# A gate as three bf16 parts, spread over features by one bf16 product with 24 rows

## The edit

After ScalarE has formed the gate, GpSimd takes three bf16 parts from it (a copy to bf16, the rest by subtraction, and again), and SyncE stores them as 24 rows, `gate_b`. In the second pass a group loads 24 x 512 bf16 instead of 8 x 512 f32, and one bf16 product with `head24`, `head8` three times over, sums and spreads them in PSUM. The setup phase forms `head24` by a copy on VectorE and two transfers from ScalarE's queue.

```diff
+    gate_b = dram("gate_b", [24, EP], BF16)
+        head24 = sb("head24", [24, P], BF16)
 # setup, ScalarE
-                act.wait_ge(spread, 16 * 12)
+                act.wait_ge(head_copied, 1)
+                for j in range(1, 3):
+                    act.dma_start(head24[8 * j:8 * j + 8, :], head24[0:8, :]).then_inc(spread, 16)
+                act.wait_ge(spread, 16 * 14)
 # setup, VectorE
                 v.sem_inc(parts_ready, 1)
+                v.wait_ge(pool_ok, 9)
+                v.tensor_copy(head24[0:8, :], head8[:, :]).then_inc(head_copied, 1)
 # softmax stage
                     gate = buf("gate", [P, SL])
+                    gate_part = buf("gate_part", [P, 3, SL], BF16)
 # softmax stage, SyncE
-                        sp.wait_ge(gate_ready, 1)
-                        sp.dma_start(by_eighth, gate[:, :]).then_inc(gate_put, 16)
+                        for j in range(3):
+                            sp.wait_ge(part_ready, j + 1)
+                            sp.dma_start(gate_b[8 * j:8 * j + 8, :].rearrange("k e -> (k e)").rearrange(
+                                "(p l) -> p l", p=P), gate_part[:, j, :]).then_inc(gate_put, 16)
...
-                        sp.wait_ge(gate_put, 16)
+                        sp.wait_ge(gate_put, 48)
+                if gates:
+                    @block.gpsimd
+                    def _(g):
+                        g.wait_ge(gate_ready, 1)
+                        for j in range(3):
+                            g.tensor_copy(gate_part[:, j, :], gate[:, :]).then_inc(part_ready, 1)
+                            if j < 2:
+                                g.wait_ge(part_ready, j + 1)
+                                g.tensor_tensor(gate[:, :], gate[:, :], gate_part[:, j, :], ALU.subtract
+                                                ).then_inc(part_link, 1)
+                                g.wait_ge(part_link, j + 1)
 # second pass
-            gate = bufs("gate", [8, EG])
+            gate = bufs("gate", [24, EG], BF16)
 # second pass, SyncE
-                    sp.dma_start(gate[h][:, :], gate_d[:, bass.ds(g * EG, EG)]).then_inc(loaded_g[h], 16)
+                    sp.dma_start(gate[h][:, :], gate_b[:, bass.ds(g * EG, EG)]).then_inc(loaded_g[h], 16)
 # second pass, TensorE
-                    pe.matmul(bk(3), head8[:, :], gate[h][:, :], start=True, stop=True).then_inc(gate_spread, 1)
+                    pe.matmul(bk(3), head24[:, :], gate[h][:, :], start=True, stop=True).then_inc(gate_spread, 1)
```

More of the change, by code:

```diff
@@ L262, in bass_gnn @@
             FULL, REST = E // L, E % L
-            mapped, map_set, head_link = sem("mapped"), sem("map_set"), sem("head_link")
+            mapped, map_set, head_link, head_copied = (
+                sem(n) for n in ("mapped", "map_set", "head_link", "head_copied"))
             gates_turned, gates_copied = sem("gates_turned"), sem("gates_copied")
@@ L1383, in softmax_weights @@
                     gate = buf("gate", [P, SL])
-                    gate_loaded, gate_link, gate_ready, gate_put = (
-                        sem(n) for n in ("gate_loaded", "gate_link", "gate_ready", "gate_put"))
+                    gate_part = buf("gate_part", [P, 3, SL], BF16)
+                    gate_loaded, gate_link, gate_ready, gate_put, part_link, part_ready = (
+                        sem(n) for n in ("gate_loaded", "gate_link", "gate_ready", "gate_put", "part_link", "part_ready"))
                 loaded, link, ends_ready, back_ready = (sem(n) for n in ("loaded", "link", "ends_ready", "back_ready"))
```

## The program it belongs to

```python
h = _layer_norm(h, ln1_g, ln1_b)
h_skip = h
...
h_att = jax.nn.elu(agg)                       # agg: [n, 8 heads, 16]
...
gate_feat = h_skip @ W_gself + pm @ W_gneigh + b_gate
gate = jax.nn.sigmoid(gate_feat @ W_gr + b_gr)    # [n, 8]
h_att = h_att * gate[:, :, None]              # each gate times 16 features
h2 = h_att.reshape(n, H * D) @ W_hr + b_hr + h_skip
h2 = _layer_norm(h2, ln2_g, ln2_b)
out = jax.nn.elu(h2 @ W_si + b_si) + h2
```

## Where the time went without the edit

| what | value |
|---|---|
| time, median of 3 | 3928.48 us (3908.74 to 3929.48) |
| profiled execution: its time, its span | 3932.53 us, 3930.8 us |
| busy, whole span | PE 72%, DVE 79%, ACT 67%, POOL 63% |
| second pass, 3040 to 3100 us | PE 59.24 of 60, DVE 52.44, ACT 46.68, POOL 25.67 |

### Profiler output for the unedited kernel

How to read it: one execution, slowest core, us unless ns; L and a number is a source line. 1 busy time by engine, 2 the same in 40 slices (tenths; PEclk the granted TensorE clock), 3 DMA queues, 4 the chain that set the end, 5 groups by cost and what they waited for, 6 DMA issues and landing times. The chain is left out here.

```text
span 3930.8 us, 60955 instructions
## 1 busy us (share of the span) xinstructions
PE 2835.4 (72%) x15479; PEld 1909.1 (49%) x15479; DVE 3107.7 (79%) x7196; ACT 2649.5 (67%) x6247; POOL 2490.2 (63%) x2371
## 2 busy tenths in 40 slices
PE   3777774577888488888888688888838998878200
PEld 2444442355666366555556444444415776766200
DVE  5999996789999699999999589888867886777200
ACT  3989985477888678787787489888855776222000
POOL 4777772577777566666665567666603444777576
PEclk9999997688887799999999799999968999999655
DMA  3777775699887456565565478777746776999311
GB/s 119 258 243 251 246 242 171 197 268 269 287 284 254 158 184 203 188 197 188 197 195 185 163 245 261 260 245 248 251 143 226 262 260 214 390 394 395 128 44 41
DMA packets 396793, 880.16 MB, mean 224 GB/s; under 512 B 97063, under 2 KB 101784, under 8 KB 396640
## 3 DMA queue, kind: packets, MB, share of 16 engines
q1 hardware_dynamic: 336072, 787.90, 58.0%
q0 software_dynamic: 56448, 88.63, 8.9%
q10 hardware_dynamic: 4152, 2.28, 0.3%
HBM read 499.81 MB, written 381.94 MB: 224 GB/s over the span
## 5 line engine op out<-in xcount | busy, mean ns | idle before, releaser
L647 POOL DMA_INDIRECT l_xin<-t_n,l_index x392 | 451.2, 1151 | 230.7 <-issue 133.9
L647 POOL DMA_INDIRECT l_xin<-in_x_dram,l_index x392 | 446.8, 1140 | 167.3 <-issue 107.9
L647 POOL DMA_INDIRECT l_xin<-t_x,l_index x196 | 212.8, 1086 | 184.0 <-DVE l_index L636 137.7
L1611 POOL DMA_INDIRECT row_map<-edge_row,scat_i x196 | 208.4, 1063 | 161.4 <-POOLq L81 93.9
L2383 POOL DMA_INDIRECT l_xin<-t_n,maps_i x196 | 230.0, 1173 | 88.7 <-issue 48.9
L594 POOL TENSOR_TENSOR l2b_small<-l2b_small,half 128x4 f32<-128x4 f32 x98 | 98.5, 1005 | 291.7 <-DVE l2b_small L582 291.7
L1616 POOL DMA_INDIRECT maps_i<-row_map,ends_i x196 | 218.2, 1113 | 70.8 <-issue 65.2
L2392 POOL DMA_INDIRECT out_dram<-l_res,scat_i x196 | 192.9, 984 | 84.7 <-issue 62.1
L2410 ACT ACTIVATE l_nT<-ps 128x1024 f32<-128x1024 f32 x49 | 50.2, 1024 | 235.9 <-PE ps L2437 235.9
L594 POOL TENSOR_TENSOR l1n_small<-l1n_small,half 128x8 f32<-128x8 f32 x98 | 173.1, 1766 | 28.4 <-DVE l1n_small L582 27.1
L812 ACT ACTIVATE l0n_n<-l0n_u,l0n_small 128x128 f32<-128x128 f32 x392 | 156.0, 480 | 31.8 <-DVE l0n_small L716 31.5
(11 more groups left out here) (394 smaller groups left out, 9681.8 us busy)
## 6 DMA issues: line engine op xcount, KB each, us to landing
l0n_x<-in_x_dram SPq DMA_DIRECT2D x49, 512.0 KB, 5.2
hd_e<-l_hT SPq DMA_DIRECT2D x98, 256.0 KB, 4.8
t_x<-l0n_x SPq DMA_DIRECT2D x49, 512.0 KB
t_n<-l0n_n SPq DMA_DIRECT2D x49, 512.0 KB
l0m_x<-in_x_dram SPq DMA_DIRECT2D x49, 512.0 KB, 7.7
t_x<-l0m_x SPq DMA_DIRECT2D x49, 512.0 KB
t_n<-l0m_n SPq DMA_DIRECT2D x49, 512.0 KB
l1n_n<-t_n SPq DMA_DIRECT2D x49, 512.0 KB
```

Source lines behind the costliest of these rows:

```text
L647: g.indirect_dma_start(out=dst[:, w, :], out_offset=None, in_=table, in_offset=bass.IndirectOffsetOnAxis(ap=index[:, w:w + 1], axis=0), bo ...
L1611: g.indirect_dma_start(out=row_map, out_offset=bass.IndirectOffsetOnAxis(ap=scat_i[:, t:t + 1], axis=0), in_=edge_row[:, t:t + 1], in_offs ...
```

## Expected

The prediction took TensorE to set the second pass's pace, with VectorE capping the gain at 38 us; about two thirds, 25 us, less 1.3 for the setup gave about 24 us less: 3905 us, range 3888 to 3926.

## Measured

About level: a run takes 0.27% more time than it did.

The change makes the kernel 1.0027 times as long, with a 95% interval of 1.0016 to 1.0038: about 10.6 us slower (0.0027 x 3915.5; 6 to 15 us). The medians are 3929.33 us for 3915.52 before, 13.8 us apart, which lies in that interval too. About 24 us less had been forecast. The two profiled executions alone would have misled: the one of the change has the shorter span, 3923.0 for 3930.8 us, because the stretch between the setup and the softmax stage, where nothing was changed, happened to take 12 us less. So stages are compared here, and the whole only by its repeated times.

What follows compares the result with a forecast made beforehand.

Steps and rivals of the forecast that it cites:

- TensorE sets the pace of the second pass: Second pass: TensorE, busy 59.2 to 59.5 of 60 us, sets 7.07 us a group, with VectorE close behind.
- the 25 us of gain: Second pass: about two thirds of VectorE's cap of 38 us, about 0.52 us a group.
- The product saves 0.89 us of TensorE's time: Second pass, each group: one bf16 product of 392 ns replaces two records of 639 ns, leaving TensorE 6.1 us.
- VectorE allows 6.3 us a group: Second pass: VectorE's 7.07 x 53.3 / 60 = 6.3 us caps the gain at 0.77 us a group, 38 us over the pass.
- the 7.07 us of the forecast: Second pass: the time for a group of edges before the change, taken as set by TensorE.
- The transfers leave some waits: Second pass: small waits remain and transfers must rise from 0.77 to about 0.85, so about 0.52 us a group.
- GpSimd's steps lie off the path: Softmax stage: five steps, at most some 18 us, end near 2932, before the last weights are stored at 2947.
- The forecast's way to a slower kernel: GpSimd below half speed beside VectorE delays queued stores, transfers keep second pass's pace: about 3940 us; slower by over 0.5%: 0.06.
- The setup: End of the setup phase: two more transfers on ScalarE's queue add about 1.3 us.

## Afterwards

### Why the prediction was wrong

**What the time went to.** The kernel is slower by 0.27% because GpSimd's split of the gate into three parts slows VectorE on the path of the softmax stage, and the shorter product gives almost nothing back. With the split alone added to the kernel before, that stage took 59.5 us for 51.5 and the whole kernel 0.24% more. With the new product alone, without GpSimd's work, the stage took 51.2 us and the whole 1.0005 times as long (0.9988 to 1.0023). The seven profiled kernels with the split have stages of 59.1 to 60.4 us, the four without it 51.2 to 51.6. That difference, 8.0 us in the mean, and 1.7 us for the setup make 9.7 us, close to the 10.6 that were measured (6 to 15). Of the 8.0 us VectorE's longer steps are 7.43; the rest is that the stage's loads landed some 0.6 us later in the mean in the kernels with the split, for which no run shows the reason.

**"TensorE sets the pace of the second pass": the step that failed.** It was read from TensorE's busy share, 59 of 60 us, and gave the 25 us of gain. Busy did not mean that shorter work would help. TensorE turns normed rows, ScalarE forms the tile yT from them, and only then can TensorE go on; the gate's product lay in this wait. In quiet stretches the next step started 1.02 us after the gate's product in both kernels, and groups were 6.91 us apart in both. With other work moved into the wait, where the next step follows at once, the f32 product took 0.96 us of TensorE's time and the bf16 one 0.22: both fit into 1.02. Issuing the bf16 product twice lengthened the pass by 2 us, where 11 would have been the full price. With three quarters of two loads left out, so that few late transfers blur it, the pace was 6.91 us with the f32 product and 6.89 with the bf16 one. The Trainium skill, "Perfetto Trace Analysis", section "Identifying the Most-Contended Engine", says that TensorE's matmul busy share is not a good measure of how close a kernel is to roofline, because matmuls are pipelined. In this trace too the share said little of what could be saved: TensorE showed 60.00 of 60 us busy with the f32 product and the lighter loads, and could still do 0.7 us less for each group without a gain in pace.

**"The product saves 0.89 us of TensorE's time": mis-sized.** The forecast took two f32 records of 639 ns, 1.28 us, less 0.39. A record overlaps the next one. From the start of the product to the start of the next step it was 0.96 us less 0.22, a saving of some 0.73 us a group (6.84 us for 6.11 between groups when TensorE waits for nothing).

**"VectorE allows 6.3 us a group".** This bound was mis-sized. It came from VectorE's busy share, and left out the short waits for its own last result. With the lighter loads and with TensorE's wait filled, VectorE took 6.59 us a group where it waited for nothing but its own results, and the mean pace was 6.72. So from the 7.07 us of the forecast at most some 0.5 us a group could be had before VectorE stopped it, not 0.77; of the 6.91 that yT allows, 0.3.

**"The transfers leave some waits".** Right in kind, too small in size. With other work moved into TensorE's wait for yT and the gate loaded earlier, the pass took 375.3 us with the bf16 product and 375.9 with the f32 one, and with the bf16 one TensorE waited 17.8 us of 290 for two of the loads. Three limits lay within some 0.4 us of each other: the wait for yT at 6.9, VectorE at 6.6, and the late loads, with a mean of 7.0. Removing work from an engine beneath all three was worth next to nothing.

**"GpSimd's steps lie off the path".** GpSimd's own time was right: some 18 us forecast, 17 measured, and done 23 us before the last weights were formed. Missing, a term put at nothing, was what it does to VectorE, which is on the path: VectorE's second scan took 5.68 us beside GpSimd for 3.49 alone, and three further steps were longer, 2.89 us for 1.79, 3.11 for 0.15 and 1.33 for 0.16. Together with the steps between them they took 16.40 us for 8.97. The forecast's way to a slower kernel had GpSimd beside VectorE in it, but as stores held back in SyncE's queue; none was held, and VectorE itself was slowed.

**The setup** was nearly right: 1.3 us forecast, 1.7 measured.

**What stays open.** The profiled passes with the f32 product (380.6 us before, 379.0 with the split alone) were some 5 us longer than those with the bf16 one (375.4 in the change, 374.6 with the product alone). But with the wait filled and the gate loaded earlier the f32 kernel had 375.9 us too. Whether the product is worth these few microseconds, a fifth of the gain that was forecast, can't be told from single profiles, and the repeated times do not show it. That the loads are late has to do with the amount: with only a quarter of the bytes of two loads, in the same number and order, VectorE in the kernel before waited 0.7 us in 270 for the load that its first step needs, where it had waited 15.5 in 290. Whether SyncE's fixed order has a part in it as well was not separated.

### What to carry to other kernels

Before an engine's work is shortened, look behind the piece: if the next step waits for another engine's answer to the step in front of it, a piece shorter than that wait is free. Lengthening it tests this cheaply, by the time from its start to the next step's start and not by the length of its record. A floor for another engine is the time from one group's first step to the next in a stretch without outside waits, not busy share times pace. And work given to an idle GpSimd beside a busy VectorE is priced by what VectorE loses, not only by when GpSimd ends.

### What the runs showed of the hardware

VectorE's two-input steps over 128 x 1568 f32 were slower beside GpSimd's elementwise steps: the scan 5.68 us for 3.49, the subtraction 2.89 for 1.79, the same in the change and with the split alone. GpSimd suffered too: its copy to bf16 took 1.74 us where it ran beside small steps of VectorE for the most part, and 4.50 beside the scan. The Trainium skill, "GPSIMD Engine Reference", section "1. Specifications", states that GpSimd's SBUF interfaces are shared with VectorE, with contention when VectorE has two SBUF inputs; the slowed steps here have two or more, and the trace agrees.

The times in the change read as if the two engines took turns rather than ran side by side at a lower speed. The scan ended 3.28 us after GpSimd's subtraction, GpSimd's copy 1.28 us after the scan, VectorE's subtraction 1.65 us after that copy: each took about its own length from the end of the other engine's step. A turn was lost even by steps on one column: 3.11 us for 0.15, ending at 2919.91 us, 0.02 us after GpSimd's second subtraction, and 1.33 us for 0.16, again ending 0.02 us after GpSimd's step. Between the two VectorE's step over 1568 columns took its usual 1.78 us, and GpSimd's last copy, begun 0.12 us after it, took 3.00. So what VectorE lost here did not go by the length of its steps: 4.1 of the 7.43 us were lost by two that take 0.15 us each. The times show this order; they do not show what keeps it.
